# Shared expert's output: x added by TensorE in the bank, the bank copied by ScalarE

**Profiler page.** One profiled execution on the slowest core, in us unless ns is written; L12 is line 12 of the kernel. 1 busy time (PEld: TensorE's weight loads), 2 busy tenths in 40 slices (PEclk: granted clock), 3 DMA queues, 4 the chain that ended last, 5 costly groups with the idle time before them and its releaser, 6 DMA issues. The chain is left out here.

```text
span 1351.4 us, 19799 instructions
## 1 busy us (share of the span) xinstructions
PE 1146.6 (85%) x5740; PEld 867.4 (64%) x5740; DVE 1272.7 (94%) x1665; ACT 984.9 (73%) x1810; POOL 976.2 (72%) x511
## 2 busy tenths in 40 slices
PE   2927999799997989799889979799888989797875
PEld 2604666466665767677767767677766767676764
DVE  7598999989989999999999999999999999999993
ACT  1426566455663898898898888898898898987871
POOL 0206888978977568787777867777778778787885
PEclk9758999899998999999899989999899989999999
DMA  9894546746555667677676677668676676767751
GB/s 334 304 410 177 183 161 210 250 166 192 175 192 174 208 183 228 193 228 208 194 236 190 213 204 221 193 207 214 201 238 189 203 201 210 225 197 213 218 187 16
DMA packets 124506, 281.91 MB, mean 209 GB/s; under 512 B 16928, under 2 KB 66224, under 8 KB 124272
## 3 DMA queue, kind: packets, MB, share of 16 engines
q1 hardware_dynamic: 94240, 231.63, 52.0%
q0 software_dynamic: 29296, 45.88, 14.6%
q10 hardware_dynamic: 864, 3.15, 0.6%
HBM read 222.69 MB, written 61.57 MB: 210 GB/s over the span
## 5 line engine op out<-in xcount | busy, mean ns | idle before, releaser
L1116 POOL TENSOR_TENSOR scanbuf<-scanbuf,spreadbuf 128x1024 f32<-128x1024 f32 x255 | 653.6, 2563 | 237.0 <-DVE y L1190 232.2
L1200 DVE TENSOR_TENSOR_SCAN scanbuf<-scanbuf,state,y 128x512 f32<-128x512 f32 x384 | 468.8, 1261 | 0.0
L890 ACT ACTIVATE scanbuf<-region,am 128x512 f32<-128x512 f32 x512 | 340.2, 715 | 108.0 <-DVE scanbuf L1200 62.9
L1190 DVE TENSOR_TENSOR y<-region,spreadbuf 128x512 f32<-128x512 f32 x512 | 364.4, 755 | 0.0
L699 PE MATMUL y<-ident,scanbuf 128*128 128x128 f32 x2048 | 281.7, 283 | 67.2 <-POOL scanbuf L1116 66.4
L699 PEld LDWEIGHTS y<-ident,scanbuf 128*128 128x128 f32 x2048 | 242.6, 146 | 118.7 <-POOL scanbuf L1116 93.0
L655 PE MATMUL fh<-moebuf,wp 128*128 128x256 f32 x992 | 252.0, 399 | 32.2 <-ACT moebuf L902 29.9
L1127 POOL DMA_INDIRECT out<-moebuf,iy x124 | 226.8, 1829 | 42.7 <-issue 12.8
L655 PEld LDWEIGHTS fh<-moebuf,wp 128*128 128x128 f32 x992 | 190.5, 199 | 82.8 <-ACT moebuf L902 40.7
L1200 DVE TENSOR_TENSOR_SCAN scanbuf<-scanbuf,y 128x512 f32<-128x512 f32 x128 | 148.5, 1201 | 0.3 <-ACT scanbuf L890 0.3
L1104 POOL DMA_INDIRECT slot_inputs<-moebuf,slot x96 | 114.2, 1190 | 21.2 <-issue 20.6
(11 more groups left out here) (143 smaller groups left out, 1422.7 us busy)
## 6 DMA issues: line engine op xcount, KB each, us to landing
spreadbuf<-bc_rows SPq DMA_DIRECT2D x256, 512.0 KB, 4.8
wp<-in_packs SPq DMA_DIRECT2D x62, 514.0 KB, 5.1
moebuf<-slot_inputs SPq DMA_DIRECT2D x62, 258.0 KB, 5.2
wp<-in_packs SPq DMA_DIRECT2D x62, 257.0 KB, 4.9
slot_inputs<-gatedbuf POOLq DMA_DIRECT2D x17, 903.0 KB, 22.0
region<-in_x SPq DMA_DIRECT2D x4, 1024.0 KB, 9.4
xn_rows<-region SPq DMA_DIRECT2D x8, 512.0 KB, 5.8
xa<-in_x SPq DMA_DIRECT2D x8, 512.0 KB, 6.4
```

The costliest lines, as they stand in the source:

```text
L890: e = sa.activation(dA[q % DAR][:, i, :], delta[:, d, :], ACT.Exp, scale=am[:, at:at + 1])
L1116: gp.tensor_tensor(hC[q % 3], h[q % 3], Cb[k % 2], ALU.mult).then_inc(s_hC, 1)
L1190: dv.tensor_tensor(dBu[i][:, :], du[:, d, :], Bb[k % 2][:, i, :], ALU.mult).then_inc(s_dBu, 1)
L1200: dv.tensor_tensor_scan(h[q % 3][:, i, :], dA[q % DAR][:, i, :], dBu[i][:, :], 0.0 if first else state[:, at:at + 1], ALU.mult, ALU.add).t ...
```

**Starting point.**

| | before |
|---|---|
| median time | 1354.05 us |
| time of the profiled execution | 1353.33 us |
| its span | 1351.4 us |
| VectorE (DVE) busy in the span | 1272.7 us, 94% |
| TensorE (PE) busy | 1146.6 us, 85% |
| ScalarE (ACT) busy | 984.9 us, 73% |
| GpSimd (POOL) busy | 976.2 us, 72% |
| one `drive` product (DVE, 128x512), x512 | 755 ns mean |
| one `read_out` (POOL, 128x1024), x255 | 2563 ns mean |
| shared expert in the span | about 126 to 442 us |
| DVE busy from 126 to 446 us | 307.15 of 320 us |
| PE busy there | 287.06 of 320 us |
| ACT busy there | 182.00 of 320 us |
| POOL busy there | 261.41 of 320 us |

**Computes.**

```python
xn = _layernorm(x, axis=-1)
x = x + mamba(xn) + ffn(xn)

# ffn: 15 experts, 3 of them for each row, and one shared expert of width 512 for all rows
hs = xt @ s_fc1_w.T + s_fc1_b
xs, gs = (hs[..., :FS], hs[..., FS:])
as_ = gelu(gs) * xs * s_geglu_mult
ys = as_ @ s_fc2_w.T + s_fc2_b
return (y + ys)                      # y: the sum over the chosen experts
```

**Modification.** The second product of the shared expert opens each half bank with identity times x, which puts x into the sum. ScalarE copies the finished bank to the place of x in SBUF, in the steps in which VectorE added it. VectorE's addition is dropped. The product waits for x too. `side_jobs` no longer counts the additions, so five of the 39 steps with two scatters of GpSimd change: steps 9, 18, 49, 57 and 58 now have one, and steps 23, 31, 32, 35 and 36 two.

```diff
@@ side_jobs
-            return n + {0: turn > 0, 3: 1, 4: 2, 5: 1, 7: 1}.get(step, 0)
+            return n + {3: 1, 4: 2, 5: 1}.get(step, 0)
@@ TensorE
             def shared_out(c, half, t):
                 pe.wait_ge(s_a, ND * c + ND)
+                pe.wait_ge(s_xa, (c + 1) * 16)
                 tok = (half * 2 + t) * P
+                rows = out_bank[half][:, t * DM:(t + 1) * DM]
+                pe.matmul(rows, ident[:, :], xa[:, 0, half * 2 + t, :], start=True, stop=False)
                 for f in range(ND):
-                    mm = pe.matmul(out_bank[half][:, t * DM:(t + 1) * DM], act[:, f, tok:tok + P],
-                                   w2[f // NF][:, f % NF, :], start=(f == 0), stop=(f == ND - 1))
+                    mm = pe.matmul(rows, act[:, f, tok:tok + P], w2[f // NF][:, f % NF, :], start=False,
+                                   stop=(f == ND - 1))
@@ ScalarE
+            def take_shared(c, half):
+                sa.wait_ge(s_o, 2 * c + half + 1)
+                sa.activation(xa[:, 0, 2 * half:2 * half + 2, :],
+                              out_bank[half][:, :].rearrange("p (t d) -> p t d", d=DM), ACT.Copy).then_inc(s_oc, 1)
...
                 sc, step = shared_at(s)
+                if step == 7:
+                    take_shared(sc, 0)
+                done, at = divmod(s - SHARED, SPERIOD)
+                if at == 0 and 1 <= done <= NC:
+                    take_shared(done - 1, 1)
@@ VectorE
-            def add_shared(c, half):
-                dv.wait_ge(s_o, 2 * c + half + 1)
-                dv.wait_ge(s_xa, (c + 1) * 16)
-                rows = xa[:, 0, 2 * half:2 * half + 2, :]
-                dv.tensor_tensor(rows, rows, out_bank[half][:, :].rearrange("p (t d) -> p t d", d=DM), ALU.add)\
-                    .then_inc(s_oc, 1)
...
-                elif step == 7:
-                    add_shared(sc, 0)
-                done, at = divmod(q - SHARED, SPERIOD)
-                if at == 0 and 1 <= done <= NC:
-                    add_shared(done - 1, 1)
```

More of the change, by code:

```diff
@@ L217, in mamba_moe_block @@
         s_o = sem("shared_out_ready")
-        s_oc = sem("shared_out_added")
+        s_oc = sem("shared_out_copied")
         s_zero = sem("batch_zeroed")
```

**Estimate beforehand.** VectorE, busy nearly all the time, was taken at first sight to set the pace, with TensorE binding in perhaps half the chunks. Sum: -9.3 + 3 + 3 + 2 = -1.3 us, or 1352.7 us, range 1346 to 1360.

**Effect.** Change in run time: +0.53%.

| | before | after |
|---|---|---|
| median time | 1353.7 us (6 runs, 1351.66 to 1355.78) | 1360.63 us (6 runs, 1355.66 to 1366.38) |
| ratio to before | | 1.0053, 95% interval 1.0028 to 1.0079 |
| profiled execution: time, span | 1353.33, 1351.4 us | 1355.66, 1353.7 us |
| VectorE, TensorE busy in the span | 94%, 85% | 94%, 85% |
| step 3 to step 70 of the scan | 344.76 us | 351.98 us |

What follows compares the result with a forecast made beforehand.

Steps and rivals of the forecast that it cites:

- VectorE's saving: Between 126 and 442 us, 16 additions fall away; the next instruction starts 0.58 us after each: at most 9.3 us.
- GpSimd as one of the hiders: About a third of additions precede drive products that must outlast GpSimd's long product anyway: 3 us not won.
- TensorE's added work: In the shared expert's second product, 32 identity products at 0.47 us each: 15.1 us, 1.9 us per chunk.
- TensorE's price: In perhaps half of eight chunks TensorE has no gap: 3 us of gain lost, 2 us added.
- ScalarE at no cost: ScalarE's 16 copies of about 0.6 us counted as zero: 57% busy, three steps ahead, mostly waiting for TensorE.
- The strongest case to the other side: TensorE bounds six of eight chunks (+11.4 us), two win 1.2 us each: +9 us, 1363 us; slower by over 0.3%: 0.23.

**Why the prediction was wrong.**

The forecast was 1352.7 us, no measurable change; the kernel took 1360.63 us, 0.53% more. The main cause: TensorE sets the pace at most of the places where VectorE has to wait in this stretch, and the 32 identity products are put into its order. Added alone to the kernel before they made it slower by a ratio of 1.0075 and the stretch longer by 10.1 us; taken out of the changed kernel they took the whole loss with them (0.9994).

- VectorE's saving, at most 16 x 0.58 = 9.3 us: the size of the removed work was right, its worth was not. With the additions gone and no identity product in, the kernel stood at 0.9994 of before and the stretch was 0.8 us shorter. This step failed: the forecast let GpSimd swallow a third (3 us) and TensorE another 3, and kept 3.3 us. In the kernel without identity products longer VectorE instructions swallowed 3.4 us and waiting 5.0, and of the remaining 0.8 us a part may be due to the moved scatters.
- GpSimd as one of the hiders: the mechanism was right. A pair of drive products beside GpSimd's product has to outlast it, whether an addition stands before it or not: 0.66 + 2.35 us became 2.94 us with the scan at the same distance. The size, 3 us for 3.4, came near partly by luck. The forecast counted a third of the additions as followed by such a pair; in the trace before only one of the 16 has a pair of 2.35 us right behind it, five have one of 1.29 to 1.77 us, and ten have another instruction.
- TensorE's added work: 15.1 us were forecast, from busy time that counts tails; 0.43 us from start to start give 13.8 us. Near enough.
- TensorE's price: this step failed most. The forecast took half of the chunks as bound by TensorE and let 2 us of TensorE's added work show there, without a row for that share of 4 x 1.9 = 7.6 us. The products cost 8.0 us (changed kernel against the same without them) to 10.1 us (added to the kernel before). It had been read from stretches with no gap in TensorE; but VectorE's queue meets TensorE in nearly every chunk, in the shared products and by way of ScalarE in the convolution and the softplus, and VectorE's idle time in the stretch rose from 16.2 to 29.8 us.
- ScalarE at no cost: right as far as the runs show; with the copies in and the identity products out the time was 0.9994 of before, and the 16 copies waited 0.7 us in all.
- The moved scatters, which the forecast left out: not the cause; with the scatters where they had been the changed kernel was at 1.0068, and its stretch was 3.1 us longer. They probably gave back about 3 of the 10.1 us, which leaves the 7.2 us that were measured. One profile each stands behind this, and the whole times don't separate the two kernels.
- The strongest case to the other side, TensorE the bound in six of eight chunks at 1363 us, was nearly what happened in size; slower had been given a chance of 0.23. Even the range up to 1360 us ended just below the median.

The lines that should have raised that chance were there before: TensorE busy 287 of 320 us, VectorE idle 12.9 us, and in the stretch all but about 2 of VectorE's 16 us of waiting led back to a bank of TensorE. The Trainium skill, Perfetto Trace Analysis, "Identifying the Most-Contended Engine", names the engine with the highest occupancy, and judges TensorE by the share of its peak that it reaches and by the weight loads' busy share rather than by the products'. Occupancy and the weight loads pointed away from TensorE here: VectorE was 95% busy in the stretch before the change and the weight loads 59% (204.17 of 344.76 us). The measurement decides: 13.8 us added to TensorE cost 10.1 us, and 9.3 us taken from VectorE brought at most 0.8. The share of the products, 310.12 of 344.76 us, was 90%.

**What to carry to other kernels.**

An engine that is 95% busy need not be the one that sets the pace: here VectorE's busy time contained products that only outlasted GpSimd's, and nearly all of its waits led back to TensorE. Before work is moved from the busiest engine to another, follow each of its waits, through engines that only pass a bank on, to the first cause; if this is the engine that is to get the work, expect most of it to show (here 8.0 to 10.1 of 13.8 us) and the saving on the other side to be given back at the next such wait (here 5.0 of 9.3 us). And where the change moves a third thing along, as the scatters here, measure that by itself. Compare kernels between two instructions that both have, not by spans, when the part ahead of the change varies by more than the effect.

**What the runs showed of the hardware.**

- The part ahead of the shared expert varies from execution to execution: the first scan of step 3 started between 106.92 and 113.26 us in the eight profiles, with unchanged work ahead of it. That is as much as the change costs; the cause was not looked for.
- In the stretch itself the first step varied too, from 6.17 to 6.94 us. Behind it single parts repeat closely: over steps 12 to 19 the changed kernel and the kernel before with the identity products added both ran 2.55 to 2.58 us ahead of the kernel before, so the three agree within 0.03 us over eight steps.
- Without the 96 scatters GpSimd was busy 161.89 of 339.77 us instead of 276.25 of 344.76, and the stretch got only 5.0 us shorter: it had gained 5.0 us by step 21 already, and after a wait of 3.47 us for TensorE only 1.4 of them were left at step 22.
